# A sampled-softmax loss with 40 row gathers: gather indices, masks and the order of the work redesigned

## The diff under test

- **Last rows spread.** The tables get 5120 copies of their last row behind them, and the clamp is no longer to 124,999 but to 124,999 + 128 * column + partition (`limits`, an iota on POOL), so that ids beyond the table read different copies.
- **Semaphores by group.** Each x group and each group of labels has its own; the waits of a gather for an earlier gather go.
- **Gathers paced by TensorE's counts.** POOL waits for `w_turned`, `b_turned`, `x_turned` and, from tile 6 of x on and for all labels, for `logits_ok`, the count of scored tiles, by two tables.
- **A small gather ahead.** 16 rows, before `rows` is there; nothing uses them.
- **Sampled rows twofold.** A table `after_twice` has each row's 64 numbers twice and the bias (129 numbers). One transpose then fills all 128 partitions, and `raise_w` and `lower_w` are one instruction a quarter in place of two.
- **Accumulating masks.** Masks hold 1 instead of 1e9; the logits are 2^-30 of their size in PSUM, and L512's scale gives it back. DVE's mask is a tensor_scalar on one tensor operand (the ids as f32, converted once by ACT) with an accumulator output that nothing reads. DVE makes 8 masks, ACT 8.
- **Orders.** The biases are split in two steps (quarters 0 to 2, then 3) and turned by quarter; the memsets of `b_parts` and `ones` move to DVE; the orders on all engines are new.
- **Dots and the end.** The dots leave the loop: tiles 0 to 7 and 8 to 11 in two batches (a product and a reduction each), tiles 12 to 15 one by one with the base as start value. The loss is max(gap, 0) + ln(1 + exp(-|gap|)) with gap = ln(sum) - lowest + log_count - dot.

```diff
+SPREAD = P * (CORR + TILES)
-ACT_MASKS = (0, 2, 4, 6, 8, 10, 12, 13, 15)
+ACT_MASKS = (0, 1, 2, 5, 8, 10, 12, 14)
+SCORED_BEHIND_X = (0, 0, 0, 0, 0, 0, 1, 1, 1, 2, 2, 3, 4, 5, 5, 6)
+SCORED_BEHIND_LABELS = (7, 8, 8, 9, 9, 10, 11, 11, 11, 12, 13, 13, 14, 14, 15, 16)
+T_GROUPS = [(0, 8), (8, 12), (12, 13), (13, 14), (14, 15), (15, 16)]
...
         def _(pool):
+            pool.iota(limits[:, :], pattern=[[P, COLS]], base=VOCAB - 1, channel_multiplier=1).then_inc(limits_ok, 1)
             pool.memset(ident[:, :], 0.0).then_inc(ident_zero, 1)
...
+            pool.wait_ge(limits_ok, 1)
+            pool.indirect_dma_start(warm_rows[:, :], None, after,
+                                    bass.IndirectOffsetOnAxis(ap=limits[0:WARM, 0:1], axis=0)).then_inc(warm_in, 16)
             pool.wait_ge(rows_ok, 1)
             for j in range(SAMPLE_TILES):
-                gather(w_rows[:, j, :], after, j).then_inc(w_in[j // 2], 16)
+                if j == 6:
+                    pool.wait_ge(w_turned, 1)
+                gather(w_rows[:, j, :], after_twice, j).then_inc(w_in[j // 2], 16)
             for g in range(len(X_GROUPS)):
-                if g >= 2:
-                    pool.wait_ge(x_in[g % 2], x_arrived(g - 2))
                 for t in range(*X_GROUPS[g]):
-                    gather(x_rows[:, t, 0:EMBED], front, MOV + t).then_inc(x_in[g % 2], 16)
-            for t in range(TILES):
-                if t >= T_SEMS:
-                    pool.wait_ge(t_in[t % T_SEMS], 16 * (t // T_SEMS))
-                gather(t_rows[:, t, :], after, LAB + t).then_inc(t_in[t % T_SEMS], 16)
+                    if t == 0:
+                        pool.wait_ge(w_turned, 2)
+                    elif t == 2:
+                        pool.wait_ge(b_turned, 3)
+                    elif t in (4, 5):
+                        pool.wait_ge(x_turned, t - 3)
+                    elif t >= 6 and SCORED_BEHIND_X[t] > SCORED_BEHIND_X[t - 1]:
+                        pool.wait_ge(logits_ok, SCORED_BEHIND_X[t])
+                    gather(x_rows[:, t, 0:EMBED], front, MOV + t).then_inc(x_in[g], 16)
+            for k, (a, b) in enumerate(T_GROUPS):
+                for t in range(a, b):
+                    if t == 0 or SCORED_BEHIND_LABELS[t] > SCORED_BEHIND_LABELS[t - 1]:
+                        pool.wait_ge(logits_ok, SCORED_BEHIND_LABELS[t])
+                    gather(t_rows[:, t, :], after, LAB + t).then_inc(t_in[k], 16)
...
+            turn_w(0)
+            keep_busy(2)
+            turn_w(1)
+            keep_busy(4)
+            turn_w(2)
+            turn_b(0)
+            turn_b(1)
+            turn_b(2)
+            keep_busy(3)
+            turn_w(3)
+            turn_x(0)
+            turn_b(3)
+            turn_x(1)
+
+            turned_behind = {1: (2,), 2: (3,), 3: (4,), 6: (5,), 8: (6, 7), 10: (8,)}
...
             act.wait_ge(row_in, 16)
+            nc.scalar.copy(sample_f[:, :], sample_ids[:, :]).then_inc(sample_f_ok, 1)
             act.wait_ge(labels_ok, 1)
             square(0)
             hit(0)
+            square(1)
             raise_w(0)
             act.wait_ge(tries_ok, 1)
             nc.scalar.activation(exp_tries[:, :], tries[:, :], ACT.Exp, scale=-1.0).then_inc(exp_tries_ok, 1)
+            hit(1)
             raise_w(1)
             act.wait_ge(count_ok, 1)
             nc.scalar.activation(log_count[:, :], count[:, :], ACT.Ln).then_inc(log_count_ok, 1)
+            square(2)
+            raise_w(2)
+            hit(2)
+            act.wait_ge(b_turned, 2)
+            nc.scalar.mul(b_parts[0:2, 0:BANK], psum[0:2, 4, :], SHRINK).then_inc(b_low_ok, 1)
+            square(5)
             raise_w(3)
             raise_x(0)
+            act.wait_ge(b_turned, QUARTERS)
+            nc.scalar.mul(b_parts[0:2, BANK:], psum[0:2, 5, :], SHRINK).then_inc(b_high_ok, 1)
             raise_x(1)
+            hit(5)
+            square(8)
             raise_x(2)
+            hit_behind = {0: 8, 4: 10, 7: 12, 12: 14}
+            raised_behind = {0: 3, 2: 4, 4: 5, 6: 6, 8: 7, 9: 8}
+            squared_behind = {1: 10, 5: 12, 9: 14}
...
             def make_mask(t):
-                V.scalar_tensor_tensor(masks[:, t, :], sample_ids[:, :], label[:, t:t + 1],
-                                       big[:, 0:1].to_broadcast([P, SAMPLES]), ALU.is_equal,
-                                       ALU.mult).then_inc(dve_mask, 1)
+                V.tensor_scalar(masks[:, t, :], sample_f[:, :], label[:, t:t + 1], None, ALU.is_equal, ALU.add,
+                                accum_out=hits[:, t:t + 1]).then_inc(dve_mask, 1)
...
             lower_w(0)
             lower_w(1)
+            dve.wait_ge(log_count_ok, 1)
+            split_b(0, 3)
             lower_w(2)
+            dve.wait_ge(sample_f_ok, 1)
             make_mask(DVE_MASKS[0])
+            split_b(3, 4)
             lower_w(3)
             lower_x(0)
+            make_mask(DVE_MASKS[1])
             lower_x(1)
-            make_mask(DVE_MASKS[1])
+            make_mask(DVE_MASKS[2])
...
+            masked_behind = {1: DVE_MASKS[3], 4: DVE_MASKS[4], 7: DVE_MASKS[5], 9: DVE_MASKS[6], 12: DVE_MASKS[7]}
+            lowered_behind = {0: 2, 1: 3, 4: 4, 5: 5, 7: 6, 9: 7, 11: 8}
...
+            for k in range(BATCHES):
+                dot(k)
+            dve.wait_ge(log_sums_ok, 1)
+            link(V.tensor_tensor(base[:, :], log_sums[:, :], lowest[:, :], ALU.subtract))
+            link(V.tensor_tensor(base[:, :], base[:, :], log_count[:, SAMPLE_TILES:], ALU.add))
+            dve.wait_ge(dot_ok, BATCHES)
+            V.tensor_tensor(gap[:, 0:BATCHED], base[:, 0:BATCHED], dots[:, 0:BATCHED], ALU.subtract).then_inc(gap_ok, 1)
+            for k in range(BATCHES, len(T_GROUPS)):
+                dot(k)
+            dve.wait_ge(gap_ok, 1 + TILES - BATCHED)
+            V.scalar_tensor_tensor(neg_gap[:, :], gap[:, :], -1.0, gap[:, :], ALU.mult, ALU.min).then_inc(neg_gap_ok, 1)
+            dve.wait_ge(rest_ok, 1)
+            V.scalar_tensor_tensor(loss[:, :], gap[:, :], 0.0, rest[:, :], ALU.max, ALU.add).then_inc(loss_ok, 1)
...
+    arrays["after_twice"] = np.concatenate([got["L0_rec_after_emb"], arrays["after"]], axis=1)
+    for k in ("front", "after", "after_twice"):
+        arrays[k] = np.concatenate([arrays[k], np.repeat(arrays[k][-1:], SPREAD, axis=0)])
```

More of the change, by code:

```diff
@@ L34, with log_uniform_loss @@
 LN2_LOW, LN2_HIGH = -0.00021219444, 0.6933594
-def log_uniform_loss(nc, ids, sample_row, front, after, out):
+def log_uniform_loss(nc, ids, sample_row, front, after, after_twice, out):
     f32, f32r, i32 = mybir.dt.float32, mybir.dt.float32r, mybir.dt.int32
@@ L138, in x_arrived @@
         def x_arrived(g):
-            return sum(16 * (b - a) for a, b in X_GROUPS[g % 2:g + 1:2])
+            a, b = X_GROUPS[g]
+            return 16 * (b - a)
         def x_cols(g):
@@ L366, in _ @@
+            square(8)
             raise_x(2)
-            square(8)
-            between = {0: (hit, 8), 1: (hit, 10), 2: (square, 12), 3: (square, 13), 4: (hit, 13),
-                       5: (square, 15), 6: (hit, 15)}
-            behind = {0: (square, 10), 2: (hit, 12)}
-            for u in range(TILES // 2):
-                exps(2 * u)
-                if 2 * u + 4 < TILES:
-                    raise_x(group_of(2 * u + 4))
-                if u in between:
-                    make, t = between[u]
-                    make(t)
-                exps(2 * u + 1)
-                if u in behind:
-                    make, t = behind[u]
-                    make(t)
@@ L386, in _ @@
-            act.wait_ge(shifted_ok, 1)
-            nc.scalar.activation(weights[:, :, :], shifted[:, :, :], ACT.Exp).then_inc(weights_ok, 1)
-            act.wait_ge(total_ok, 1)
-            nc.scalar.activation(log_total[:, :], total[:, :], ACT.Ln).then_inc(log_ok, 1)
+            hit_behind = {0: 8, 4: 10, 7: 12, 12: 14}
+            raised_behind = {0: 3, 2: 4, 4: 5, 6: 6, 8: 7, 9: 8}
+            squared_behind = {1: 10, 5: 12, 9: 14}
+            for t in range(TILES):
+                exps(t)
+                if t in hit_behind:
+                    hit(hit_behind[t])
+                if t in raised_behind:
+                    raise_x(raised_behind[t])
+                if t in squared_behind:
+                    square(squared_behind[t])
@@ L548, in _ @@
[L548 to L553 removed]
+                if t == 1:
+                    make_mask(masked_behind[t])
+                if t in lowered_behind:
+                    lower_x(lowered_behind[t])
```

205 lines of the change are left out of this document (93 added, 112 removed).

## The program it belongs to

```
inputs         = front_emb[movie_id]                       # 2048 x 64
true_logits    = sum(inputs * after_emb[labels]) + bias[labels] - log(count(labels))
sampled_logits = inputs @ after_emb[sampled_ids].T + bias[sampled_ids] - log(count(sampled_ids))
sampled_logits = where(sampled_ids == labels[:, None], sampled_logits - 1e9, sampled_logits)
logits         = concatenate([true_logits, sampled_logits], axis=1)   # 2048 x 1025
loss           = logsumexp(logits, axis=1) - true_logits
```

## The kernel as it stood

| | us |
|---|---|
| median of 3 runs without the profiler | 69.26 (69.15 to 69.82) |
| the profiled execution, from its first to its last instruction (the span) | 79.0 |
| PE, DVE, ACT, POOL busy in it | 42.1, 47.2, 46.3, 42.3 |
| TensorE's mean granted clock in it | 0.838 |

### Profiler output for the unedited kernel

The page is one execution under the profiler, slowest core; times in us unless marked ns, Lnnn a source line. Parts: engine busy times, 40 slices in busy tenths (PEclk is TensorE's granted clock), DMA queues, the critical chain, the costliest instruction groups (busy, mean ns, idle before and its releaser), DMA issues.

```text
span 79.0 us, 638 instructions
## 1 busy us (share of the span) xinstructions
PE 42.1 (53%) x139; PEld 27.1 (34%) x139; DVE 47.2 (60%) x148; ACT 46.3 (59%) x74; POOL 42.3 (54%) x49
## 2 busy tenths in 40 slices
PE   0002599871059969253905605903996796769000
PEld 0002167140047655041604205503573565537000
DVE  0698886780071682648080093622965999998950
ACT  6049996712293092896084023079619895999770
POOL 7578686736868668578776868664680000000000
PEclk9999999998555899999999555555557999999995
DMA  0822121222344575968548689779689100000000
GB/s 7 221 65 33 18 34 17 29 25 17 25 25 18 25 24 18 30 19 21 24 23 30 20 18 29 20 18 33 21 18 30 4 0 8 0 0 0 0 0 4
DMA packets 1715, 1.91 MB, mean 24 GB/s; under 512 B 944, under 2 KB 944, under 8 KB 1712
## 3 DMA queue, kind: packets, MB, share of 16 engines
q0 software_dynamic: 1280, 1.33, 42.7%
q1 hardware_dynamic: 432, 0.55, 2.6%
HBM read 1.87 MB, written 0.01 MB: 24 GB/s over the span
## 4 chain that ended last, share of the span: by engine, by line
issue 26%; PE 21%; DVE 18%; ACT 10%; POOL 9%; another core or an unknown queue 8%; DMA 5%; DVEq 0%
POOL w_rows L219 9%; PE psum L291 8%; DVE psum L512 7%; PE psum L289 7%; ACT psum L339 6%; PE psum L290 5%; DVE masks L404 5%; DMA w_rows<-after,rows 3%; DVE xT L420 2%; DMA id_cols<-ids 2%; DVE lowest L512 1%; ACT masks L311 1%; PE psum L244 1%; DVE prod L521 1%
## 5 line engine op out<-in xcount | busy, mean ns | idle before, releaser
L512 DVE CUSTOM_DVE_ANT_0 psum<-psum,masks 128x1024 f32<-128x1024 f32 x16 | 19.7, 1231 | 16.4 <-PE psum L291 9.1
L289 PE MATMUL psum<-wT_high,xT 128*128 128x512 f32 x32 | 16.4, 511 | 21.3 <-issue 10.5
L339 ACT ACTIVATE psum<-psum,lowest 128x1024 f32<-128x1024 f32 x16 | 17.2, 1077 | 7.7 <-issue 5.2
L219 POOL DMA_INDIRECT t_rows<-after,rows x16 | 16.9, 1058 | 6.5 <-issue 4.7
L219 POOL DMA_INDIRECT x_rows<-front,rows x16 | 15.8, 990 | 6.9 <-issue 4.0
L289 PEld LDWEIGHTS psum<-wT_high,xT 128*128 128x128 f32 x32 | 7.1, 222 | 27.5 <-issue 21.2
L291 PE MATMUL psum<-b_parts,ones 128*128 128x512 f32 x32 | 14.8, 463 | 0.0
L290 PE MATMUL psum<-wT_low,xT 128*128 128x512 f32 x32 | 14.7, 460 | 0.0
L311 ACT ACTIVATE masks<-sample_ids,neg_label 128x1024 f32<-128x1024 int32 x9 | 10.3, 1140 | 3.1 <-DMA sample_ids<-sample_row 3.1
L334 ACT ACTIVATE xT<-psum 64x256 fp32r<-64x256 f32 (+1 forms) x9 | 3.0, 349 | 13.7 <-remote 7.4
L317 ACT ACTIVATE masks<-masks,ln_big 128x1024 f32<-128x1024 f32 x9 | 10.3, 1142 | 0.1
(11 more groups left out here) (78 smaller groups left out, 33.2 us busy)
## 6 DMA issues: line engine op xcount, KB each, us to landing
sample_ids<-sample_row SPq DMA_DIRECT2D x1, 512.0 KB, 3.9
x_rows<-front,rows POOLq DMA_INDIRECT x16
t_rows<-after,rows POOLq DMA_INDIRECT x16
w_rows<-after,rows POOLq DMA_INDIRECT x8
id_cols<-ids SPq DMA_DIRECT2D x1, 20.0 KB, 1.7
out<-loss SPq DMA_DIRECT2D x1, 8.0 KB, 1.4
```

The source lines that it names most:

```text
L219: return pool.indirect_dma_start(dst, None, table, bass.IndirectOffsetOnAxis(ap=rows[:, col:col + 1], axis=0))
L289: nc.tensor.matmul(o, x, wT_high[:, part], start=True, stop=False)
L339: nc.scalar.activation(logits(t), logits(t), ACT.Exp, bias=lowest[:, 0, t:t + 1], scale=-1.0, accum_out=sums[:, t:t + 1]).then_inc(exp_ok, 1)
L512: V.tensor_tensor_reduce(out=logits(t), in0=logits(t), in1=masks[:, t, :], scale=1.0, scalar=3e38, op0=ALU.add, op1=ALU.min, accum_out=low ...
```

## Forecast, written ahead of the run

Gathers of one repeated row were taken as the bound; after the change, POOL's issue and the loop end together. Span 57.6 plus 0.2, 0.7 and 0.5 gives 59.0; with 2.6 around it, 61.6 us, range 58.5 to 68.0.

## On the chip

New time over old: 0.863, so faster.

The kernel after takes 59.98 us (59.87 to 60.15, five runs) where the one before takes 69.26 (69.15 to 69.82, five runs too). The ratio is 0.863, with an interval of 0.858 to 0.867: 9.3 us less. The forecast was 61.6 us with a range of 58.5 to 68.0.

What follows compares the result with a forecast made beforehand.

Steps and rivals of the forecast that it cites:

- The hot row: Gathers whose ids clamp to the same last table row: 1.27 us of transfer each, 0.23 us once copies are read.
- last label: Landing of the final label gather: 54.5 us after the change, paced by POOL's issue at 1.25 us a gather.
- The price of the masks: VectorE's new masks in the loop: taken as 1.28 us each, the same as the old ones.
- around the span: Time of a run outside its profiled span: taken as 2.6 us, true value said to be between 2.6 and 9.4.
- first score: TensorE's first score matmuls at the loop's start: predicted to begin at 17.1 us, before at 22.55.
- end of the last minimum: End of VectorE's loop: 51.0 us, from a start at 20.0, 27.6 of work and 3.4 idle.
- The additions: Added to the 57.6 us span: 0.2 for wider sampled rows, 0.7 for POOL's waits, 0.5 for jitter; span 59.0.
- The late counts: TensorE's semaphore counts, 7.9 us late in the trace, set aside for timed runs; rival that they stay: 65.6 us, 6%.
- the 9.4: Rival: 9.4 us lie outside the span, not 2.6, so the equal-row transfers were nearly hidden; 68.4 us, 12%.
- The copies do spread: Answers a rival: copies side by side still act as one place, gathers stay at 1.27 us; 65.7 us, 10%.
- Masks at the double rate: Rival: five VectorE masks at 0.65 us take 2.8 us off the loop; 60.4 us in all, 7%.
- The half-clock rival: TensorE stays at half clock in the loop and becomes the bound: 74.1 us, or 68.9 for half the loop; 7%.

## Afterwards

### Why the prediction was right, and where it wasn't

**The hot row** was right in its mechanism. Transfers of the equal rows cost 1.27 us a gather and 0.15 once they are spread. Undoing the spreading loses 4.0 us, and doing it alone gains 4.4, where the prediction has the last label land 8.0 us earlier by it (62.5 to 54.5). The prediction quoted the Trainium skill, SBUF — State Buffer, "A bandwidth-pool intuition that's wrong (but worth ruling out)", for a port's 22.5 GB/s; the traces agree as far as their 22 to 25 GB/s go, and that a port is the place was not tried.

**The price of the masks** is the step that failed. "With 0.23 us a gather the DMA no longer limits, POOL's issue does", at 1.25 us each, holds for the kernel after. With the masks of before it does not: with the rows alone spread, seven masks held seven issues, and the last came at 55.93 where the prediction has 52.0. The edit "accumulating masks" was priced as VectorE's time alone, 1.28 us on both sides, which is what was measured, and so at nothing. Its worth is 3.5 us on top of the spread rows and 4.7 on the kernel after, about as much as the spreading. The two go together: with the hot row left, its transfers are later than the held issues, as the run with semaphores of their own shows. The new masks with the hot row left, on the kernel before, were not run. The signs were there: in the trace of before four gathers last 1.28 to 1.91 us. The Trainium skill, SBUF — State Buffer, "SBUF: two separate sides", names both forms that take the shared port from GpSimd, an operation in the two-port mode and one with two inputs in SBUF, the second only against a GpSimd operation that reads SBUF. I took only the first and weighed it against the change, where the second spoke for it. The trace agrees with both: issues of 1.13 to 1.89 us beside the two-operand mask, 1.02 to 1.38 beside the fast one, 0.94 to 0.95 beside the accumulating one. Whether the gather's reading of its indices from SBUF is what is held was not tried.

**The total came out** because it was built from the state after, in which no mask holds a gather, plus what lies around the span, and not from before minus savings. Term by term: first score 17.1, measured 17.34; first minimum 20.0, measured 19.90; end of the last minimum 51.0, measured 49.93, since the loop has 2.4 us over its 27.6 of work where I took 3.4; last label at 54.5, its dot at 54.86; loss at 55.8, measured 56.07; span 57.6 without the additions, measured 58.0. The additions (0.2 for wide rows, 0.7 for pacing, 0.5 for jitter) were 1.4 us where 0.4 was needed, and around the span are 2.1 us, not 2.6. These two make 1.5 of the 1.6 us by which the forecast was high; the rest is that the profiled execution was 0.2 us above the median.

**The late counts** were set aside rightly: a second profile has a span of 66.9. But the number they were used for, 66.7 us for an execution with prompt counts, came out by luck, from a sum with two wrong parts in it: the last gather of that one trace, and an end of 3.9 us. The 2.6 us around the span rest on this sum, and so does a part of the forecast. In the second profile the dot of tile 14 runs at 61.36 and 5.5 us follow, since the last minimum stands behind it.

**The rivals.** Around the span are 2.1 us, so the 9.4 falls. The copies do spread. Masks at the double rate are not what this form does, and the run that had them was slower by 2.0 us, where the rival has them faster by 1.2. Late counts did not come back in any run. The clock stayed at full speed to the end of the loop, with TensorE at work 23.3 of 30 us. That a denser loop keeps it there is not shown. In the second profile of the kernel before TensorE is at work 7.0 of the 17.0 us from 43.2 to 60.2, less than in either of the long stretches of the earlier trace rows, and the clock is 0.97; it was at work 14.8 of the 17.0 us before:

```profile
26.10:43.10 17.00, 14.77 (x64) 10.63 (x64) 16.30 (x26) 16.94 (x28) 12.22 (x13) 1.00 0.56 23
43.20:60.20 17.00, 6.98 (x27) 4.31 (x25) 9.49 (x38) 9.19 (x15) 10.70 (x12) 0.97 0.82 25
```

In the kernel after with its rows not spread the clock is 0.64 from 18.6 to 23.4, behind 2.6 us in which TensorE was at work 0.67. The half-clock rival's own sum has a slip: its half case adds half of 14.5 us, while 74.1 less 61.6 is 12.5, so that it should read 67.9 and not 68.9, and some six tenths of the loop at half clock, not half of it, would be needed to reach 69.3.

**The waits.** The pacing was forecast to cost 0.7 us and costs nothing. The small gather was taken as 0; the runs lie 0.3 to 0.4 us under the kernel after without it, which their intervals don't tell from 0.

### What to carry to other kernels

Indices that clamp to one row made a gather eight times dearer in transfer here (1.27 us for 0.15); 5120 copies of that row behind the table cured it. Where GpSimd issues gathers all the time, the form of VectorE's instructions can count more than their duration: here two tensor operands in SBUF, or the double rate, held back an issue that began beside them, and a form that runs no faster but leaves GpSimd alone was worth 4.7 and 2.0 us. Look at the single issues of a queue (0.94 us, then one of 1.89), not at their mean, and profile a second time where a span lies far above the timed runs.

### What the runs showed of the hardware that was not expected

- A tensor_scalar of 1024 f32 a partition takes 0.75 us without and 1.28 us with an accumulator output, and only the first delays a gather's issue.
- A gather's issue that begins while VectorE runs an instruction with two tensor operands in SBUF ends 0.82 us behind that instruction's end, in all 16 held cases of two traces; one already running is not held, and one that began 0.07 us behind the start was let through. A product of 128x520 in 0.7 us does it as well as a mask (1.34, 1.36 and 1.45 us in three kernels).
- The delays add up in full on POOL's queue: 3.7 us long issues and a last issue 3.7 us later, 4.6 and 4.5, 2.1 and 1.9 in three kernels.
- In one profiled execution of the kernel before TensorE's semaphore counts came several us late (7.9 in the earlier trace rows), and in none of the thirteen others; there the minima wait for TensorE 1.2 us in sum at most.
